# One load on another queue and a new order of instructions on four engines of a two-layer kernel

**Profile.** The page is one execution under the profiler, slowest core; times in us unless marked ns, Lnnn a source line. Parts: engine busy times, 40 slices in busy tenths (PEclk is TensorE's granted clock), DMA queues, the critical chain, the costliest instruction groups (busy, mean ns, idle before and its releaser), DMA issues.

```text
span 98.1 us, 2002 instructions
## 1 busy us (share of the span) xinstructions
PE 88.6 (90%) x627; PEld 82.7 (84%) x627; DVE 84.4 (86%) x189; ACT 78.1 (80%) x143; POOL 69.0 (70%) x92
## 2 busy tenths in 40 slices
PE   3999999949979999899999999999995797999960
PEld 3899999939869788788898999899994696999950
DVE  1089899989999999999999999999999999486470
ACT  2297649998999989999978999969992997998000
POOL 4049899999979999898979779996972056009100
PEclk9999999999999999999999999999999999999997
DMA  1999994000003700920000000000000000300205
GB/s 56 301 365 398 424 407 197 3 3 3 0 0 65 149 7 3 172 42 0 0 0 0 10 0 0 0 0 0 0 7 0 0 0 0 107 10 30 77 2 212
DMA packets 3866, 7.48 MB, mean 76 GB/s; under 512 B 528, under 2 KB 2576, under 8 KB 3600
## 3 DMA queue, kind: packets, MB, share of 16 engines
q1 hardware_dynamic: 3344, 6.29, 17.1%
q0 software_dynamic: 288, 1.05, 5.6%
q10 hardware_dynamic: 224, 0.02, 0.2%
HBM read 5.26 MB, written 1.05 MB: 64 GB/s over the span
## 4 chain that ended last, share of the span: by engine, by line
DVE 39%; issue 17%; PE 12%; POOL 11%; ACT 10%; DVEq 1%; POOLq 0%; ACTq 0%
DVE run L751 10%; PE bank L1113 8%; DVE bank L779 5%; DVE num L779 4%; PE bank L1086 4%; DVE num L262 3%; DVE bank L791 2%; POOL kv L232 2%; DVE bank L786 2%; POOL ek_own L403 2%; DVE hm L852 2%; ACT own L567 2%; DVE num L808 2%; DVE outb L323 1%; DVE bank L797 1%
## 5 line engine op out<-in xcount | busy, mean ns | idle before, releaser
L289 POOL TENSOR_TENSOR h_lo<-h,h_hi 128x512 fp32r<-128x512 f32 x9 | 12.8, 1419 | 11.8 <-ACT h_hi L296 6.1
L751 DVE TENSOR_TENSOR_SCAN run<-bank,kv 128x256 f32<-128x256 f32 x32 | 19.9, 669 | 0.1
L981 PE MATMUL bank<-ident 128*128 128x128 f32 x138 | 17.3, 286 | 1.5 <-POOL ident L365 1.5
L981 PEld LDWEIGHTS bank<-ident 128*128 128x128 f32 x138 | 16.3, 148 | 1.5 <-POOL ident L365 1.5
L1113 PE MATMUL bank<-h_hi,w2T 128*128 128x256 f32 x64 | 15.7, 284 | 1.7 <-DVE h_lo L289 1.2
L1086 PE MATMUL bank<-xin_hi,w1T 128*128 128x256 f32 x64 | 16.3, 293 | 0.6 <-DVE xin_lo L283 0.6
L1086 PE MATMUL bank<-xin_lo,w1T 128*128 128x256 f32 x64 | 15.6, 282 | 0.0
L1036 PE MATMUL bank<-num,AT 128*128 128x256 f32 x64 | 15.3, 382 | 0.3 <-DVE hm L852 0.3
L1113 PE MATMUL bank<-h_lo,w2T 128*128 128x256 f32 x64 | 15.4, 281 | 0.0
L1052 PE MATMUL bank<-hm,BT 128*128 128x256 f32 x64 | 14.5, 380 | 0.1
L1113 PEld LDWEIGHTS bank<-h_hi,w2T 128*128 128x128 f32 x64 | 12.0, 188 | 2.1 <-DVE h_lo L289 1.4
(11 more groups left out here) (110 smaller groups left out, 183.7 us busy)
## 6 DMA issues: line engine op xcount, KB each, us to landing
w_nat<-in_w_dram SPq DMA_DIRECT2D x2, 1024.0 KB, 8.2
FT<-in_fside_dram SPq DMA_DIRECT2D x4, 256.0 KB, 3.7
x_nat<-in_x_dram SPq DMA_DIRECT2D x4, 256.0 KB, 4.8
w_sign<-w_below POOLq DMA_DIRECT2D x2, 512.0 KB, 4.7
out_dram<-outb SPq DMA_DIRECT2D x3, 256.0 KB, 2.2
AT<-in_A_dram SPq DMA_DIRECT2D x1, 512.0 KB, 11.1
BT<-in_Bw_dram SPq DMA_DIRECT2D x1, 512.0 KB, 11.9
out_dram<-outb SPq DMA_DIRECT2D x2, 128.0 KB, 2.0
```

What stands on the lines that cost most here:

```text
L289: eng.tensor_tensor(h_lo[:, b % 2, 2 * j:2 * j + 2], h32[:, b % 2, 2 * j:2 * j + 2], h_hi[:, b % 2, 2 * j:2 * j + 2].bitcast(F32), ALU.sub ...
L751: dve.tensor_tensor_scan(run[:, r, c, q], decay_ps[:, l, c, b:b + 1].broadcast_to([P, T]), kv[:, b, c, q], 0.0, ALU.mult, ALU.add).then_in ...
L981: pe.transpose(bank[MISC_BANK][:, 0:P], ident[:, :], ident[:, :])
```

**Timings so far.**

| what | value |
|---|---|
| median of 3 runs | 100.12 us (100.03 to 100.19) |
| the profiled execution, its own time | 99.95 us |
| span of its profile | 98.1 us |
| granted TensorE clock, mean | 0.993 |
| TensorE matmul busy | 88.6 us (90%) |
| VectorE busy | 84.4 us (86%) |
| ScalarE busy | 78.1 us (80%) |
| GpSimd busy | 69.0 us (70%) |
| one F tile of 256 KB, issue to landing (median of 4) | 3.7 us |
| first two issues on SyncE's queue | from 0.74 us, 0.86 us in all |
| idle of TensorE from 70 to 80 us, and from 80 to 90 us | 1.73 us, 0.55 us |

**Computes.**

```python
def _bi_wkv(r, k, v, w, u, time_emb):       # k = v = fside, r = x, time_emb = cond
    tf = sigmoid(sum(time_emb, axis=-1))[:, None, None]
    decay = exp(-exp(w))[None, :] * (0.5 + 0.5 * tf[:, :, 0])
    ek = exp(minimum(k, 30.0)); ekv = ek * v
    # a = a * decay + ekv_t ; b = b * decay + ek_t, scanned forward and in reverse
    euk = exp(minimum(u + k, 30.0))
    num = nf + nb - ekv + euk * v
    den = df + db - ek + euk
    return sigmoid(r) * (num / maximum(den, 1e-08)) * (0.8 + 0.2 * tf)

x = x + L0_ffn(L0_cond(x, F, F, w, u, cond), A, Bw, Wg)   # gate = argmax(softmax(x Wg)); one expert of 8
x = x + L1_ffn(L1_cond(x, F, F, w, u, cond), w1, b1, w2, b2)  # gelu(x ternary(w1)^T + b1) ternary(w2)^T + b2
```

**Patch.** The load of `cond_cols` moves from second place on ScalarE's queue to first place on SyncE's queue, ahead of the F and x tiles. The steps of GpSimd, ScalarE, VectorE and TensorE are the same ones on the same engines, in another order (ScalarE switches its function table as often as before, at other places). Nothing is computed otherwise.

```diff
--- before.py
+++ after.py
@@ -336,6 +336,7 @@
             def load_x(b):
                 sp.dma_start(x_nat[:, NT * b:NT * (b + 1)], x_tiles[b]).then_inc(x_loaded[b], 16)
 
+            sp.dma_start(cond_cols[:, :], cond).then_inc(cond_loaded, 16)
             load_F(0)
             load_F(1)
             load_x(0)
@@ -408,71 +409,71 @@
                 pool.dma_start(w_sign[:, k], w_below[:, k], accum_op=ALU.add).then_inc(w_joined[k], 16)
 
             clip_first_keys(pool, 1)
+            gains()
             times_values(pool, 0)
-            gains()
-            times_values(pool, 1)
+            seed(pool, 0, 0, DEN)
+            factors()
+            seed(pool, 0, 1, DEN)
             clip_keys(pool, 2)
-            factors()
-            seed(pool, 0, 0, DEN)
+            times_values(pool, 2)
             seed(pool, 0, 0, NUM)
             cap_own_keys(0, (0, 1))
+            seed(pool, 0, 2, NUM)
+            times_values(pool, 1)
+            own_values(pool, 0, 0)
+            seed(pool, 0, 2, DEN)
+            add_num(pool, 0, 0)
+            seed(pool, 0, 1, NUM)
+            times_sigmoid(pool, 0)
+            num_times_rec(0, 0)
+            clip_keys(pool, 3)
+            own_values(pool, 0, 1)
+            add_num(pool, 0, 1)
             cap_own_keys(0, (2, 3))
-            own_values(pool, 0, 0)
-            seed(pool, 0, 1, DEN)
-            seed(pool, 0, 1, NUM)
-            add_num(pool, 0, 0)
-            times_sigmoid(pool, 0)
-            clip_keys(pool, 3)
-            num_times_rec(0, 0)
-            seed(pool, 0, 2, DEN)
-            times_values(pool, 2)
-            own_values(pool, 0, 1)
-            seed(pool, 1, 0, NUM)
-            add_num(pool, 0, 1)
             times_sigmoid(pool, 1)
             times_values(pool, 3)
             num_times_rec(0, 1)
-            seed(pool, 0, 2, NUM)
-            join_signs(0)
             own_values(pool, 0, 2)
             cap_own_keys(1, (0, 1, 2, 3))
             add_num(pool, 0, 2)
+            seed(pool, 0, 3, DEN)
+            times_sigmoid(pool, 2)
+            join_signs(1)
             seed(pool, 0, 3, NUM)
-            times_sigmoid(pool, 2)
+            num_times_rec(0, 2)
+            own_values(pool, 1, 0)
+            join_signs(0)
+            seed(pool, 1, 0, NUM)
             seed(pool, 1, 0, DEN)
-            seed(pool, 0, 3, DEN)
-            num_times_rec(0, 2)
-            join_signs(1)
             own_values(pool, 0, 3)
             add_num(pool, 0, 3)
             times_sigmoid(pool, 3)
-            own_values(pool, 1, 0)
+            num_times_rec(0, 3)
             add_num(pool, 1, 0)
-            num_times_rec(0, 3)
             add_one(0)
             times_tanh(pool, 0)
             num_times_rec(1, 0)
             seed(pool, 1, 1, DEN)
-            own_values(pool, 1, 3)
+            own_values(pool, 1, 2)
             xin_low(pool, 0)
+            seed(pool, 1, 1, NUM)
             own_values(pool, 1, 1)
-            seed(pool, 1, 1, NUM)
-            own_values(pool, 1, 2)
+            add_one(1)
             add_num(pool, 1, 1)
-            add_one(1)
             times_tanh(pool, 1)
+            seed(pool, 1, 2, NUM)
             h_low(pool, 0, 0)
-            seed(pool, 1, 2, NUM)
             xin_low(pool, 1)
+            h_low(pool, 0, 1)
             seed(pool, 1, 2, DEN)
-            h_low(pool, 0, 1)
+            add_num(pool, 1, 2)
+            h_low(pool, 0, 2)
+            h_low(pool, 1, 0)
             add_one(2)
             add_one(3)
-            h_low(pool, 0, 2)
-            add_num(pool, 1, 2)
-            h_low(pool, 1, 0)
             h_low(pool, 1, 2)
             h_low(pool, 1, 3)
+            own_values(pool, 1, 3)
             h_low(pool, 2, 0)
             h_low(pool, 3, 1)
             h_low(pool, 3, 3)
@@ -480,7 +481,6 @@
         @block.scalar
         def _(act):
             act.dma_start(vec[:, :], vectors).then_inc(vec_loaded, 16)
-            act.dma_start(cond_cols[:, :], cond).then_inc(cond_loaded, 16)
             act.preload_act_table_set("natural_log_exp_and_others")
 
             def decay_exps():
@@ -587,98 +587,98 @@
                                    bias=bT[:, f:f + 1], scale=0.5).then_inc(h32_ready, 1)
 
             cond_exp()
+            first_key_exp(0)
             decay_exps()
-            first_key_exp(0)
             first_key_exp(1)
             key_exp(1)
+            key_exp(2)
             u_exps()
-            key_exp(2)
-            key_exp(3)
             act.preload_act_table_set("sigmoid_and_others")
             sigmoid(0)
             sigmoid(1)
             sigmoid(2)
+            sigmoid(3)
+            act.preload_act_table_set("natural_log_exp_and_others")
+            key_exp(3)
             own_keys(0, 0)
-            sigmoid(3)
             own_keys(0, 1)
-            act.preload_act_table_set("natural_log_exp_and_others")
             log_den(0, 0)
             reciprocal(0, 0)
             abs_sum(0)
             abs_sum(1)
             log_den(0, 1)
-            own_keys(0, 2)
             reciprocal(0, 1)
             gate_exp(0)
             signs(0)
-            own_keys(0, 3)
+            own_keys(0, 2)
             copy_mask(0)
             signs(1)
             log_den(0, 2)
+            gate_exp(1)
+            own_keys(1, 0)
             reciprocal(0, 2)
-            gate_exp(1)
+            own_keys(0, 3)
+            copy_mask(1)
             keep_x1(0)
             act.preload_act_table_set("gelu_and_others")
             tanh(0)
-            copy_mask(1)
-            ternary(0, 1)
-            own_keys(1, 0)
+            act.preload_act_table_set("natural_log_exp_and_others")
+            log_den(0, 3)
+            reciprocal(0, 3)
+            gate_exp(2)
             own_keys(1, 1)
-            act.preload_act_table_set("natural_log_exp_and_others")
-            gate_exp(2)
-            log_den(0, 3)
+            ternary(1, 1)
             ternary(0, 0)
-            reciprocal(0, 3)
-            ternary(1, 1)
+            copy_mask(2)
             keep_x1(1)
-            copy_mask(2)
             log_den(1, 0)
             reciprocal(1, 0)
+            own_keys(1, 2)
+            ternary(0, 1)
+            ternary(1, 0)
+            gate_exp(3)
+            xin_high(act, 0)
+            keep_x1(2)
             own_keys(1, 3)
-            ternary(1, 0)
-            xin_high(act, 0)
-            gate_exp(3)
-            own_keys(1, 2)
-            keep_x1(2)
             log_den(1, 1)
             reciprocal(1, 1)
             act.preload_act_table_set("gelu_and_others")
             tanh(1)
+            gelus(0, 0)
             copy_mask(3)
-            gelus(0, 0)
             gelus(0, 1)
+            h_high(act, 0, 0)
             h_high(act, 0, 1)
-            h_high(act, 0, 0)
             gelus(0, 2)
+            tanh(2)
+            xin_high(act, 1)
             gelus(0, 3)
-            xin_high(act, 1)
-            tanh(2)
             h_high(act, 0, 2)
             h_high(act, 0, 3)
             keep_x1(3)
+            tanh(3)
             gelus(1, 0)
-            tanh(3)
+            gelus(1, 1)
             h_high(act, 1, 0)
-            gelus(1, 1)
+            h_high(act, 1, 1)
             gelus(1, 2)
+            gelus(1, 3)
             act.preload_act_table_set("natural_log_exp_and_others")
             log_den(1, 2)
             reciprocal(1, 2)
-            h_high(act, 1, 1)
             h_high(act, 1, 2)
             log_den(1, 3)
+            h_high(act, 1, 3)
             reciprocal(1, 3)
             xin_high(act, 2)
             act.preload_act_table_set("gelu_and_others")
-            gelus(1, 3)
-            h_high(act, 1, 3)
             gelus(2, 0)
             h_high(act, 2, 0)
             gelus(2, 1)
+            h_high(act, 2, 1)
             xin_high(act, 3)
             gelus(2, 2)
             h_high(act, 2, 2)
-            h_high(act, 2, 1)
             gelus(2, 3)
             gelus(3, 0)
             h_high(act, 3, 0)
@@ -871,44 +871,44 @@
             forward(0, 0, NUM)
             key_caps()
             backward(0, 0, DEN)
-            forward(0, 1, NUM)
+            forward(0, 2, NUM)
+            forward(0, 2, DEN)
             backward(0, 0, NUM)
             add_den(0, 0)
-            forward(0, 2, DEN)
+            forward(0, 1, NUM)
             backward(0, 1, DEN)
             backward(0, 1, NUM)
             den_times_rec(0, 0)
             add_den(0, 1)
             ratio(0, 0)
-            forward(1, 0, NUM)
-            forward(0, 2, NUM)
+            forward(0, 3, DEN)
             gate(0)
             thresholds()
-            backward(0, 2, DEN)
-            forward(0, 3, DEN)
-            den_times_rec(0, 1)
+            forward(1, 0, NUM)
             gate_index(0)
             expert_mask(0)
+            den_times_rec(0, 1)
+            backward(0, 2, NUM)
+            backward(0, 2, DEN)
             ratio(0, 1)
-            forward(1, 0, DEN)
             select_expert(0, 0)
```

(92 more changed lines are left out.)

**Forecast.** VectorE was taken to set the pace from about 6 to 82 us, then TensorE. Gains of 0.4 + 1.8 = 2.2 us, less 0.4 us for new small waits, gave 1.8 us: 98.3 us, range 97.1 to 99.8 us.

**After the run.** The edit saved 2.4% of the run time.

The changed kernel takes 97.71 us (median of 4 runs, 97.61 to 97.76) against 100.16 us before (4 runs on the same chip). The ratio is 0.9757, with a 95% interval of 0.9738 to 0.9776: 2.4 us less. The profiled execution took 97.69 us, with a span of 95.9 us.

The account below looks back on a forecast made before the run.

Parts of the forecast that it names:

- The waits for GpSimd: Late VectorE products of two SBUF tiles overlapping GpSimd: 2.7 us excess, two or three of four freed, about 1.8 us.
- TensorE as the next bound: After 70 us: TensorE's idle 1.7 us, then about 0.55 us, limits what can be passed on.
- The start: Condition's load first on SyncE's queue: sum over a microsecond earlier, first scan and first ratio 0.4 us earlier.
- new small waits: Allowance across the new orders: 0.4 us of the 2.2 us sum lost, leaving 1.8 us.
- The way to slower: Four engines in fixed orders meet a new wait, costing more than the collisions: 100.8 us; chance of slower 0.11.

**Why the prediction was right on the gain, and wrong on where the start and the end of it lie.**

**The main cause.** The change took the kernel from 100.16 to 97.71 us, for the larger part because VectorE's products of two SBUF tiles no longer wait for GpSimd in the stretch where TensorE waits for VectorE. Four of them took 1.34, 1.18, 1.44 and 1.53 us between 69 and 82 us of the profile and take 0.83, 0.68, 0.68 and 0.69 us now. TensorE's idle time from 70 to 90 us went from 2.28 us to 0.04 us. In the kernel before, it consists of three waits, all for VectorE, in TensorE's timeline:

```profile
74.82 0.38 PE L1113 MATMUL bank<-h_hi,w2T 128*128 128x256 f32 x1 [1.15 <-DVE h_lo L289]
77.55 0.39 PE L1086 MATMUL bank<-xin_hi,w1T 128*128 128x256 f32 x1 [0.58 <-DVE xin_lo L283]
83.15 0.39 PE L1113 MATMUL bank<-h_hi,w2T 128*128 128x256 f32 x1 [0.55 <-DVE outb L323]
```

The cause was moved both ways by edits of GpSimd's list alone. With five GpSimd steps of the kernel before in another order, three of the products shrank by 1.5 us together, TensorE's idle time from 70 to 80 us fell by 1.38 us and the kernel took 98.80 us, 1.3 us less. With two GpSimd steps of the changed kernel moved ahead, two products waited by 0.75 us each, TensorE's idle time rose by 1.40 us and the kernel took 99.12 us, 1.4 us more. In this second case 0.39 us of the idle time is a wait for GpSimd's own step, which the edit had made later, and 1.05 us a wait for VectorE.

**The waits for GpSimd (predicted: 2.7 us of excess, two or three of four freed, 1.8 us).** The mechanism was right. All four were freed; 0.25 us of waiting is left in this stretch, in a product at 70.75 us (0.14 us) and another at 76.30 us (0.11 us). The time that this gave is shown for three of them only, 1.3 us. A fifth product, at about 90 us, takes 1.36 us in both kernels, and there TensorE waits for nobody: an excess costs nothing where no third engine waits.

**TensorE as the next bound (predicted: about 2.3 us of idle time can be passed on).** Right. In the changed kernel the chain of waits is TensorE from 50 us to the last result, and TensorE is busy for 19.96 of the 20 us from 70 to 90. That is why not more was won: VectorE is only 7.01 of 10 us busy from 80 to 90 us, and TensorE never waits for it there.

**The start (predicted: the condition's sum over a microsecond earlier, the first scan and the first ratio 0.4 us earlier).** This step failed. In the kernel before, the load of the condition did release the matmul that sums it: it landed at about 4.4 us, and the matmul began at 4.41 us. But that matmul stands behind twelve warm-up transposes in TensorE's list, which end at 4.35 us in both kernels. With the load there at about 2.7 us it began at 4.28 us, 0.13 us earlier and not over a microsecond. The sum comes at 4.90 us (4.91 before) and the first scan at 6.22 us (6.23). The prediction took away the one wait and did not ask what stood just behind it, for which the row of TensorE's warm-up was enough. That the warm-up alone holds the sum now was read from the traces and not tried with a shorter one.

The load's landing varies, and the profiled execution of the kernel before is an early one. In another kernel with the load on the old queue TensorE had to wait for it, by its timeline (this one differs from the kernel before only in the order of the last results):

```profile
4.61 0.58 PE L986 MATMUL bank<-cond_cols,ones 64*128 64x4 f32 x2 [0.25 <-DMA cond_cols<-in_cond_dram]
```

In the six profiled executions with the old queue and the old early order the first scan began at 6.23 to 6.57 us, and TensorE's `expert_out(2)` stood 43.6 us behind it each time. In both with the new queue and the new early order the scan began at 6.22 us and `expert_out(2)` 43.8 us behind it, at 50.06 us, inside the range of the others (49.80 to 50.13). So the new queue takes away 0.0 to 0.35 us, and the new early order gives about 0.3 us back: the first ratio came 1.2 us later and not 0.4 us earlier (gate matmuls at 23.06 against 21.82 us), of which most was made up by 50 us. The two were not run apart. With only the late part of the new orders, and the load where it was, the kernel took 97.95 us, so the load and the early order together are worth 0.2 us at most by the medians, and the intervals overlap.

**The tail (not in the sum).** The prediction had no term for the order of the last results. Moving the two results of batch 2 ahead of the first of batch 3 in the kernel before, and nothing else, gave 99.50 us, 0.6 us less: the stores were no longer issued all at the end. In the profile the time from the last result to the end went from 3.2 to 2.7 us with the change. So the 0.4 us that the prediction gave to the start and did not find there was made good by a term that it did not have. That part of the forecast of 98.3 us is luck: two errors cancel. The 0.4 us that it set aside for new small waits were not needed; TensorE waits for nobody from 60 us on in the changed kernel, which is one reason why 97.71 us lies below the forecast.

**The sum as measured.** The five GpSimd steps gave 1.3 us, the tail 0.6 us; the sum is 1.9 of 2.4 us. The rest, 0.5 us, is not isolated. TensorE's third wait, 0.55 us until VectorE's two results of batch 0 are made, lies in it: it stayed when only the five GpSimd steps were reordered. In the kernel before, these results stand behind the fourth product, which waited (1.53 us against 0.69 us); in the changed kernel that product is short, and VectorE's list also makes one result before it and the other earlier than before. Which of the two ended the wait was not tried. The early part's possible 0.2 us lies in the rest too.

**The way to slower (predicted: a new wait, 100.8 us).** It did not come about, but the risk was larger than its price said. With the late orders of VectorE and GpSimd alone the kernel took 108.93 us, with those of TensorE and ScalarE alone 104.40 us: these fixed lists fit one another, and a list that no longer fits cost 4 to 9 us.

**How the wait works.** In the kernel before, a GpSimd difference ran from 72.94 us for 1.28 us (to 74.22), and VectorE's product, started at 73.33 us, ended at 74.77 us, 0.55 us after it. GpSimd's row in the timeline of the kernel before:

```profile
72.94 1.28 POOL L289 TENSOR_TENSOR h_lo<-h,h_hi 128x512 fp32r<-128x512 f32 x1 [0.68 <-ACT h_hi L296]
```

and VectorE's:

```profile
73.33 1.44 DVE L289 TENSOR_TENSOR h_lo<-h,h_hi 128x512 fp32r<-128x512 f32 x1
```

The one that comes second is held until the first is done, and GpSimd's instruction keeps its 1.28 us. VectorE's product takes 0.69 us by itself and ended 0.55 us behind GpSimd's here, so next to nothing of it was done before. The Trainium skill's page "SBUF — State Buffer", in "SBUF: two separate sides", says the same: the shared port pair is an exclusive lock and not a split of bandwidth, held for the whole instruction by whichever began first, and a VectorE instruction with two SBUF inputs takes part in it only against a GpSimd instruction that reads SBUF. The trace agrees: the four long products of the kernel before and the two long ones of the changed kernel with two GpSimd steps moved all end 0.55 to 0.56 us behind GpSimd's instruction; VectorE's scans and products with an input in PSUM kept to their 0.67 to 0.70 us beside the same GpSimd instructions.

**What to carry to other kernels.**

Where two engines take turns at a port, look at the length of each instruction of the engine that the others wait for, not at its mean: 1.4 us beside 0.7 us for the same shape is a wait, and its price is real only where a third engine is idle because of it (here the waits near 70 to 83 us had a price, and the one near 90 us had none). Put the other engine's short steps beside such products and its long ones elsewhere, and expect that a small delay shifts later products into new waits. Before a load is moved forward, read what stands ahead of its consumer in that engine's list and when it ends, and at the end of a kernel see that no finished result stands behind an unfinished one.

**What the runs showed of the hardware that was not expected.**

The wait falls on GpSimd as well, and can last over several instructions. In the changed kernel GpSimd's two `add_one` steps stand beside three products of VectorE in a row, which start at 70.75, 71.50 and 72.11 us. GpSimd's timeline over the first, and then over the second:

```profile
70.27 0.77 POOL L256 TENSOR_SCALAR sig<-sig,out_scale 128x512 f32<-128x512 f32 x1
```

```profile
71.03 2.24 POOL L256 TENSOR_SCALAR sig<-sig,out_scale 128x512 f32<-128x512 f32 x1
```

The first takes 0.77 us, the second 2.24 us: it ends at 73.27 us, 0.48 us after the third product's end. So back-to-back products kept GpSimd out between them. The orders are thus not clear of one another here; the wait was moved to an engine that could afford it, as GpSimd stood idle for another 0.74 us right behind that step.

A very small instruction can wait longer than it lasts. VectorE's step on 128x4 values at the start of the changed kernel took 1.18 us, where it took 0.18 us before, because GpSimd's product began 0.12 us ahead of it. VectorE's row and then GpSimd's:

```profile
11.30 1.18 DVE L733 TENSOR_SCALAR key_cap<-key_cap 128x4 f32<-128x4 f32 x1
```

```profile
11.18 1.27 POOL L232 TENSOR_TENSOR kv<-kv,FT 128x512 f32<-128x512 f32 x1
```

It ends at 12.48 us, 0.03 us after GpSimd's. This instruction has one SBUF tile and a constant, not two tiles. The Trainium skill's page "SBUF — State Buffer", in "Who interferes with whom", names `tensor_scalar` among the operations that can take the shared pair when they run in a 2-port mode; the row agrees that such a step waits, though no row here shows its mode.

Where the mixed orders left TensorE waiting, the granted clock fell too. In the run with only VectorE's and GpSimd's late orders TensorE was busy for 0.76 of the 4 us from 84 to 88 us, and from 88 to 94 us the granted clock was 0.50, the lower of its two levels (1.2 against 2.4 GHz); the changed kernel has 1.00 throughout. With only TensorE's and ScalarE's late orders, the one execution of four with a mean granted clock of 1.00 took 103.25 us, and the three with 0.97 to 0.98 took 104.34 to 104.72 us. Some part of what these two runs lost is this; it was not told apart from the waits.
